# Quantised feed-forward: input transposes between the gate and up products, and two quantisation grids interleaved on VectorE

## The diff under test

VectorE's round is rewritten (`both_grids`): the grid of x for u + 2 and the product and grid of hid for u are issued alternately, and each step waits for the step two places ahead of it (`behind`) instead of the one just ahead. On TensorE the two groups of transposes move from behind up to between gate and up. The rounds of ScalarE and GpSimd stay as they are.

```diff
@@ -3201,24 +3201,72 @@
                 s.wait()
                 dve.sem_inc(z["h_done"], 1)
 
-            STEPS = 2 * GRID + 2
-
-            def body(u, p):
-                s.base, s.n = s.before + (STEPS * u - 2 if started(u, 2) else (STEPS - 1) * u), 0
-                s.base -= GRID * without_rows(u)
-                if more(u, 2):
-                    dve.wait_ge(z["xq_ready"], u + 1)
-                    rows(u + 2, p)
+            def hidden_rows(u, p):
                 dve.wait_ge(z["up_ps"], u + 1)
                 dve.wait_ge(z["sl_ready"], u + 1)
                 s(tt(hid[:, :].rearrange("p (a n) -> p a n", a=2), sl[:, :].rearrange("p (a n) -> p a n", a=2),
                      ps[:, GB + 2:GB + 4, 0:HALF], ALU.mult))
                 s.wait()
                 dve.sem_inc(z["hid_done"], 1)
+
+            def behind(step):
+                dve.wait_ge(s.sem, step)
+
+            def both_grids(u, p):
+
+                xs, xts, xms = blocks(x[:, p, :]), blocks(xt[:, p, :]), blocks(xm[:, p, :])
+                hs, hts, hms = blocks(hid[:, :]), blocks(ht[:, p, :]), blocks(hm[:, p, :])
+                stt = nc.vector.scalar_tensor_tensor
+                dve.wait_ge(z["xq_ready"], u + 1)
+                dve.wait_ge(z["xn_ready"], u + 3)
+                x_top = s(nc.vector.tensor_reduce(xmax, xs, AX.X, ALU.max, apply_absolute_value=True))
+                dve.wait_ge(z["up_ps"], u + 1)
+                dve.wait_ge(z["sl_ready"], u + 1)
+                product = s(tt(hid[:, :].rearrange("p (a n) -> p a n", a=2), sl[:, :].rearrange("p (a n) -> p a n", a=2),
+                               ps[:, GB + 2:GB + 4, 0:HALF], ALU.mult))
+                behind(x_top)
+                x_scale = s(ts(xsc[:, p, :], xmax, 1.0 / 6.0, 1e-12, ALU.mult, ALU.max))
+                behind(product)
+                dve.sem_inc(z["hid_done"], 1)
+                h_top = s(nc.vector.tensor_reduce(hmax, hs, AX.X, ALU.max, apply_absolute_value=True))
+                behind(x_scale)
+                x_inverse = s(nc.vector.reciprocal(xiv, xsc[:, p, :]))
+                behind(h_top)
+                h_scale = s(ts(hsc[:, p, :], hmax, 1.0 / 6.0, 1e-12, ALU.mult, ALU.max))
+                behind(x_inverse)
+                x_shares = s(stt(xts, xs, 1.0 - 2.0 ** -24, bc(xiv, 2, BLK), ALU.mult, ALU.mult))
+                behind(h_scale)
+                h_inverse = s(nc.vector.reciprocal(hiv, hsc[:, p, :]))
+                behind(x_shares)
+                x_power = s(ts(xms.bitcast(I32), xts.bitcast(I32), EXPO, None, ALU.bitwise_and))
+                behind(h_inverse)
                 if started(u, 2):
                     dve.wait_ge(z["hq_ready"], u - 1)
-                grid(blocks(hid[:, :]), blocks(ht[:, p, :]), blocks(hm[:, p, :]), hmax, hsc[:, p, :], hiv)
+                h_shares = s(stt(hts, hs, 1.0 - 2.0 ** -24, bc(hiv, 2, BLK), ALU.mult, ALU.mult))
+                behind(x_power)
+                x_step = s(ts(xms, xms, 1.0, SPREAD, ALU.max, ALU.mult))
+                behind(h_shares)
+                h_power = s(ts(hms.bitcast(I32), hts.bitcast(I32), EXPO, None, ALU.bitwise_and))
+                behind(x_step)
+                dve.sem_inc(z["xg_ready"], 1)
+                behind(h_power)
+                h_step = s(ts(hms, hms, 1.0, SPREAD, ALU.max, ALU.mult))
+                behind(h_step)
                 dve.sem_inc(z["hg_ready"], 1)
+
+            STEPS = 2 * GRID + 2
+
+            def body(u, p):
+                s.base, s.n = s.before + (STEPS * u - 2 if started(u, 2) else (STEPS - 1) * u), 0
+                s.base -= GRID * without_rows(u)
+                if not more(u, 2):
+                    hidden_rows(u, p)
+                    if started(u, 2):
+                        dve.wait_ge(z["hq_ready"], u - 1)
+                    grid(blocks(hid[:, :]), blocks(ht[:, p, :]), blocks(hm[:, p, :]), hmax, hsc[:, p, :], hiv)
+                    dve.sem_inc(z["hg_ready"], 1)
+                else:
+                    both_grids(u, p)
                 if started(u, 2):
                     add(u - 2)
 
@@ -3293,10 +3341,10 @@
                             last = mm(ps[:, GB + 2 * g + a, 0:HALF], xT[:, k, :],
                                       wg[:, g, k, a * HALF:(a + 1) * HALF], start=(k == 0), stop=(k == KC - 1))
                     last.then_inc(z[name], 1)
-                if started(u, 2):
-                    turn_hidden(u - 2, p)
-                if more(u):
-                    turn(u + 1, 1 - p)
+                    if not g and started(u, 2):
+                        turn_hidden(u - 2, p)
+                    if not g and more(u):
+                        turn(u + 1, 1 - p)
                 if started(u, 2):
                     project(u - 2)
```

## What the kernel has to compute

```python
def fp4_quant_dequant(x):                      # blocks of 16 along the last dim
    scale = jnp.maximum(jnp.max(jnp.abs(xb), axis=-1, keepdims=True) / 6.0, 1e-12)
    idx = jnp.searchsorted(_MID, jnp.abs(xb / scale))
    return _GRID[idx] * jnp.sign(xb / scale) * scale      # 0 .5 1 1.5 2 3 4 6

def fp4_linear(x, w):
    return jnp.einsum('bsk,nk->bsn', fp4_quant_dequant(x), fp4_quant_dequant(w))

gate = fp4_linear(x, w_gate)                   # x: layernorm(h), 8 x 257 rows of 256; w: 704 x 256
y = fp4_linear(x, w_up)
h = h + fp4_linear(jax.nn.silu(gate) * y, w_down)         # inner rows of 704
```

## Where the time went without the edit

| | |
|---|---|
| profiled execution, own time / span | 1280.93 / 1279.2 us |
| stage: first gate matmul, last add | 1101.9, 1277 us |
| TensorE, whole program / in 1180 to 1200 | 80% / 17.67 of 20 us |
| VectorE, whole program / in 1180 to 1200 | 61% / 16.89 of 20 us |
| GpSimd, in 1180 to 1200 | 13.34 of 20 us |
| granted TensorE clock from 1120 us on | 1.00 |
| VectorE on x (256), mean: maximum, scale, inverse, shares, power, step | 0.43, 0.17, 0.26, 0.42, 0.85, 1.28 us |
| VectorE on hid (704), mean: product, then the same six | 0.89, 0.90, 0.20, 0.44, 0.89, 0.56, 0.53 us |
| TensorE a tile: gate and up, transposes of hid, of x, projection | 5.0, 0.82, 0.38, 3.0 us |

### Profiler output for the unedited kernel

One profiled execution on the slowest core, in us unless ns is written; L12 is line 12 of the kernel. 1 busy time (PEld: TensorE's weight loads), 2 busy tenths in 40 slices (PEclk: granted clock), 3 DMA queues, 4 the chain that ended last, 5 costly groups with the idle time before them and its releaser, 6 DMA issues. The chain is left out here.

```text
span 1279.2 us, 21868 instructions
## 1 busy us (share of the span) xinstructions
PE 1024.0 (80%) x6656; PEld 746.1 (58%) x6656; DVE 784.2 (61%) x1865; ACT 382.1 (30%) x943; POOL 466.3 (36%) x576
## 2 busy tenths in 40 slices
PE   0167889767999992487988988988779997798887
PEld 0155776465777762255565555665459996565555
DVE  7975666443322227376766776776705875588885
ACT  0242333101222221133433343443314542222221
POOL 4962000163000005313322242320126775476665
PEclk9978999757999995787978999998889999799999
DMA  9905400122121111642642534642240000000000
GB/s 317 332 2 178 153 0 1 63 95 78 60 62 58 58 51 38 116 96 58 118 104 52 117 96 74 126 95 46 77 144 32 0 0 1 0 9 8 16 16 17
DMA packets 66590, 94.85 MB, mean 74 GB/s; under 512 B 9176, under 2 KB 58792, under 8 KB 65232
## 3 DMA queue, kind: packets, MB, share of 16 engines
q1 hardware_dynamic: 63312, 85.48, 25.0%
q0 software_dynamic: 3200, 8.43, 2.0%
HBM read 53.28 MB, written 40.34 MB: 73 GB/s over the span
## 5 line engine op out<-in xcount | busy, mean ns | idle before, releaser
L1505 PE MATMUL ex_ps<-we_raw,ex_xT 128*128 x320 | 119.0, 496 | 0.0
L2259 DVE TENSOR_REDUCE fa_nm<-fa_ps 128x2 f32<-128x514 f32 x128 | 84.2, 691 | 49.4 <-PE fa_ps L2501 37.5
L2048 ACT ACTIVATE fa_eT<-fa_ps 128x512 f32<-128x512 f32 x128 | 73.4, 590 | 62.7 <-PE fa_ps L2554 61.2
L3293 PE MATMUL qf_ps<-qf_wg,qf_xT 128*128 128x352 f32 x272 | 89.5, 481 | 2.1 <-ACT qf_xT L3134 1.4
L2501 PE MATMUL fa_ps<-fa_ks,fa_qs 126*128 126x258 f32 x256 | 66.3, 364 | 29.2 <-DMA fa_ks<-fa_qk_rows 12.9
L1419 DVE COPY ex_hT<-ex_ps 128x384 f32<-128x384 f32 x40 | 22.3, 558 | 97.3 <-PE ex_ps L1514 92.7
L451 PE MATMUL tk_ps<-tk_u,tk_qb 64*32 64x64 f32 x1024 | 23.4, 264 | 69.7 <-POOLq L318 56.8
L2554 PE MATMUL fa_ps<-fa_qs,fa_ks 128*128 128x256 f32 x256 | 67.5, 357 | 7.3 <-ACT fa_eT L2048 7.0
L2501 PEld LDWEIGHTS fa_ps<-fa_ks,fa_qs 126*128 126x128 f32 x256 | 43.4, 218 | 50.1 <-issue 18.7
L3293 PEld LDWEIGHTS qf_ps<-qf_wg,qf_xT 128*128 128x128 f32 x272 | 50.7, 195 | 36.8 <-issue 6.9
L1505 PEld LDWEIGHTS ex_ps<-we_raw,ex_xT 128*128 128x128 f32 x320 | 56.1, 195 | 22.5 <-issue 1.8
(11 more groups left out here) (493 smaller groups left out, 2397.3 us busy)
## 6 DMA issues: line engine op xcount, KB each, us to landing
x_rows<-tk_zero SPq DMA_DIRECT2D x8, 2176.0 KB, 17.4
we_raw<-in_L_ffn_W SPq DMA_DIRECT2D x24, 384.0 KB, 8.4
fa_qs<-fa_qk_rows SPq DMA_DIRECT2D x16, 514.0 KB
fa_ks<-fa_qk_rows SPq DMA_DIRECT2D x32, 257.0 KB, 9.9
ex_xin<-x_rows SPq DMA_DIRECT2D x40, 128.0 KB
y_rows<-ex_y SPq DMA_DIRECT2D x40, 128.0 KB, 1.7
fa_rsb<-fa_rs_rows SPq DMA_DIRECT2D x32, 132.0 KB, 2.7
fa_qk_rows<-fa_qhl SPq DMA_DIRECT2D x32, 128.5 KB
```

The source lines that it names most:

```text
L1505: last = mm(ps[:, bank + t % 2, 0:HD], xT[:, t % 2, k, :], raw[:, ds(e, 1), m, k * HD:(k + 1) * HD], start=(k == 0), stop=(k == KC - 1))
L2048: cp(eT[:, j % 8, :], ps[:, ST + j % 2, :], ACT.Exp).then_inc(z["e_ready"], 1)
L2259: nc.vector.tensor_reduce(nm[:, :, j], ps[:, b:b + 2, 0:TOK], AX.X, ALU.max, negate=True).then_inc(z["max_done"], 1)
L3293: last = mm(ps[:, GB + 2 * g + a, 0:HALF], xT[:, k, :], wg[:, g, k, a * HALF:(a + 1) * HALF], start=(k == 0), stop=(k == KC - 1))
```

## On the chip

About level: a run takes 0.39% more time than it did.

The changed kernel takes 1292.76 us (median of 38 runs) against 1288.02 us (38 runs) before: ratio 1.0039, 95% interval 1.0027 to 1.0051. It is slower by about 5 us.

What follows compares the result with a forecast made beforehand. The prediction took a ring of waits through VectorE, GpSimd and TensorE to bound the changed kernel: 15 steps at 9.95 us plus 8.9 give 158.2 against 152.6, with 0.4 more, +6 us: 1294 us, range 1283 to 1306.

Steps and rivals of the forecast that it cites:

- the ring: Quantised feed-forward: VectorE, GpSimd and TensorE wait on each other from hid to next hid; 9.6 to 10.2 us, say 9.95.
- Who binds the stage before: Last stage, old kernel: VectorE bounds the 10.1 us tile step with 8.4 us of operations and small gaps.
- VectorE's own round: VectorE's work per tile in the last stage: would fall to about 8 us with the change.
- The two x steps beside GpSimd: Two VectorE steps on x, 1.28 and 0.85 us beside GpSimd, would meet it idle and take 0.29.
- the reserve of 0.1 to 0.7 us: Allowance per tile for hand-offs or a signal held behind the power step of hid: 0.1 to 0.7 us.
- The start: First tile steps of the stage: counted among the 15 steps at 9.95 us, with no extra loss.
- The sum: First to last hid: 15 steps at 9.95 us and the last at 8.9 give 158.2 against 152.6.
- the last step: Final tile step, without x: 3.0 + 0.8 + 5.0 + 0.1 = 8.9 us.
- 0.4 us in front of the first up: Start of the stage, before the first up: 0.4 us more, added to the forecast loss.
- the remark that the old order ran its first three steps in 22 us: Start of the stage before the change: first three steps in 22 us, which the new waits forbid.
- TensorE's own floor: TensorE in the last stage: 9.2 us of work a tile, plus about 0.9 of waiting before the change.
- The forecast's way to the other side: Last stage: overlap saves more, waits stay under TensorE's work, steps 9.3 us, 1284 us; chances faster 0.2, same 0.35.

## Review

### Why the prediction was right

The kernel was forecast about 6 us slower and came out 5 us slower (1288.0 to 1292.8, ratio 1.0039). The forecast gave slower a chance of 0.45 against 0.35 for no change, so its direction was held with little certainty. The main cause is a ring of waits. On VectorE the grid of x for tile u+2 was moved behind the product hid of tile u, and on TensorE the transpose of that x was moved in front of up of tile u+1; hid (silu(gate) times up) waits for up. So no tile can follow the last one in less than the sum of the ring's parts. The number that shows it: with the transpose of x alone put back behind up, and all else of the change kept, the kernel took 1270.0 us against 1287.1 before, and a tile 8.59 us in place of 9.72. Against that kernel the ring costs about 23 us, while the rest of the change gains 17 to 18; the 5 us are the difference. Of the 23, 7.4 lie in the first two tile steps (22.6 us together against 15.3), where the half clock behind the ring's waits adds to it.

Step by step:

- Who binds the stage before. Forecast: VectorE, at 10.1 us a tile, 8.4 of them operations (the busy time from 1180 to 1200 us gives 8.6). Right. With TensorE's new order alone and the old VectorE code the steps stayed at 10.07 to 10.24 us and the kernel at 1287.8 (ratio 1.0017, 0.9995 to 1.0039). That VectorE's own round would fall to about 8 us was too much: in the changed kernel it was busy for 26.0 of 40 us, 6.3 us a tile. Nothing hung on it, for the ring was longer than either.
- The two x steps beside GpSimd. Forecast: 1.28 and 0.85 us become 0.29. Right: 0.29 and 0.28. Part of it moved: the step on hid went from 0.53 to 0.93 us and GpSimd's first two steps on x from 0.73 to 0.82 and 0.89 (means of the interleaved tiles), since those now run at the same time. The Trainium skill, page "SBUF — State Buffer", section "SBUF: two separate sides", has VectorE and GpSimd share one port pair that one of them holds for a whole instruction; in the trace before, an x step that started at 1176.08 ended at 1177.51, just after GpSimd's operation ended at 1177.37, which agrees.
- The ring. Forecast: 9.6 to 10.2 us, taken as 9.95. Measured 9.71: hid to GpSimd 4.30 us (forecast 4.2 + 0.15), GpSimd 2.57 with the hand-off (2.2), transpose 0.27 (0.6), up and hand-off to hid 2.57 (2.5). The terms as written add up to 9.75 to 10.35 us and not to the 9.6 to 10.2 stated; the lower end was right, and of the reserve of 0.1 to 0.7 us for hand-offs or a signal held behind the power step of hid no more than 0.1 was needed.
- The start. Forecast: the ring at its usual length from the first step on. The first two steps took 11.39 and 11.24 us, which was not foreseen. TensorE waited 3.7 and 3.1 us for x there, the projection being absent, the granted clock fell to 0.50, and up ran in 4.2 and 3.9 us in place of 2.5. With those waits filled by matmuls without use the steps were 9.71 and 9.70 and the kernel took 1288.1 us, ratio 1.0007 (0.9987 to 1.0027).
- The sum. Forecast: 158.2 us from the first hid to the last, against 152.6. Measured 157.4. It was close because two errors met: the ring was 0.24 us a step too long (15 steps, 3.6 us) and the last step 0.5 too long, while the half clock of 3.3 us was left out. The sum also counted 0.4 us in front of the first up; from the first gate to the first hid the trace shows 7.93 us against 7.68, so 0.25. And the remark that the old order ran its first three steps in 22 us is not in the trace: they took 27.6 us, the first two 17.3. It entered no sum, but the two short steps at the end, 13.5 us before and 18.1 after, weigh about as much as those at the start.
- TensorE's own floor. Forecast: 9.2 us a tile, which gave 9.3 for the steps and 1284 us as the best case. Mis-sized: lengths of timeline rows that overlap had been added up. With the ring open TensorE was busy without a gap at 8.59 us a tile. The same error made the relief of VectorE alone look worthless; with VectorE's part alone the kernel took 1281.5 us (ratio 0.9962, 0.9941 to 0.9983), steps of 9.7.

The forecast's way to the other side, an overlap so large that the ring would hide under TensorE's work, did not come about: the ring is 9.71 us and the work 8.59.

Still open is when exactly the clock falls. The last projection ran in 5.78 us in the profiled execution of the changed kernel, at a granted clock of 0.50 from 1286 to 1293 us, and in 3.05 in the one before. It took 4.6 us with TensorE's new order alone and 3.05 us in the other four kernels. Two of these four, with the early waits filled, run the last rounds in the same order as the changed kernel and behind the same waits (1.9, 1.3 and 1.0 us), so neither the order nor the length of the waits settles it. How often other executions of the changed kernel lose these 2.7 us no trace shows; that the kernel with the longer filling (10 and 8 matmuls), whose last projection took 3.05 us, has the same ratio (1.0040) and nearly the same sum of steps (157.6 us) speaks for seldom.

### What to carry to other kernels

When a step is moved ahead of another on one engine, and its source is moved behind another on a second engine, follow the waits around once for one round: if the path comes back to the same operation one tile later, its length is a floor on the step, however idle the engines are. Read TensorE's own work from start to start in a stretch without gaps, not from the sum of its rows' lengths. When a change brings waits to TensorE, look at the granted clock of the rounds with the least work, at the start of the pipeline, for the wait can be paid twice there.

### What the runs showed of the hardware

- On VectorE an operation whose wait was already met started 0.05 to 0.10 us before the one ahead had ended; in the kernel before, where each waits for the one ahead, it started 0.03 to 0.04 us after it. In the changed kernel the ten operations from hid to the last x step have 4.68 us of lengths and took 4.07 (1188.94 to 1193.01), 0.6 us less.
- The same step on x (256 columns) took 0.29 us with GpSimd idle and up to 1.7 us beside it in the kernel before.
- Waits of 3.7 and 3.1 us on TensorE were followed by a granted clock of 0.50 and a loss of 1.7 and 1.3 us on up; waits of 0.9 us a round in the steady steps left the clock at 1.00. The length of a wait alone does not tell: behind waits of 1.2 and 0.5 us the clock fell to 0.50 in one kernel (gate 4.33 us) and stayed at 1.00 in another (gate and up together 5.00 us).
- A fp32 matmul of 352 columns is two records of 0.30 us each: ten of them took 6.08 us.
